# Attention output product moved ahead of the next pair's value unit and scores, with two heads buffers

## What was changed

The call of the output product moves from behind the scores of pair n to the head of pair n, ahead of its input transposes, value unit and scores. The product is still that of pair n-2, whose heads the attend of the step before has made. `oT` becomes two buffers that alternate from pair to pair. Count and size of the instructions stay as they were.

```diff
-        oT = sb("oT", [P, H // 2, P])
+        oT = [sb(f"oT{i}", [P, H // 2, P]) for i in range(2)]
...
-            def heads_unit(gr, name):
+            def heads_unit(gr, name, par):
...
-                act.activation(oT[:, :, S * b:S * b + S], ring[gr.bank(name)].rearrange("p (j q) -> p j q", q=S),
+                act.activation(oT[par][:, :, S * b:S * b + S], ring[gr.bank(name)].rearrange("p (j q) -> p j q", q=S),
                                ACT.Copy).then_inc(act_ev, 1)
...
                         for b in range(2):
-                            heads_unit(gr, f"O{i}{b}")
+                            heads_unit(gr, f"O{i}{b}", 1 - par)
...
-            def project(n, taken):
+            def project(n, par, taken):
...
-                    last = pe.matmul(o_ps[:, 0:D], oT[:, j, :], wo_s[:, j, :], start=(j == 0), stop=(j == H // 2 - 1))
+                    last = pe.matmul(o_ps[:, 0:D], oT[par][:, j, :], wo_s[:, j, :], start=(j == 0), stop=(j == H // 2 - 1))
...
                 for i in range(GP):
                     n, par = GP * g + i, i % 2
+                    if not (first and i < 2):
+                        project(n - 2, par, gr.done(f"O{i - 1}1", 0) if i else kept.done("O31", 0))
                     if f"P{i}" in gr.order:
                         input_unit(gr, f"P{i}", g + i // 2, 1 - i // 2)
...
                     keyed = not (last and i >= 2)
-                    if not (first and i < 2):
-                        project(n - 2, gr.done(f"O{i - 1}1", 0) if i else kept.done("O31", 0))
                     if keyed:
```

More of the change, by code:

```diff
@@ L874, in _ @@
             for b in range(2):
-                heads_unit(tail, f"O0{b}")
+                heads_unit(tail, f"O0{b}", 1)
             hidden(0, 0)
@@ L1170, in _ @@
             rows_t(0, 0, s_ps[0])
-            project(NP - 2, group_of(NG - 1, last=True).done("O31", 0))
+            project(NP - 2, 0, group_of(NG - 1, last=True).done("O31", 0))
             for t in range(2):
@@ L1176, in _ @@
             up(0, 0, s_ps[1])
-            project(NP - 1, tail.done("O01", 0))
+            project(NP - 1, 1, tail.done("O01", 0))
             rows_t(1, 1, bank[1])
```

## The program it belongs to

```python
def attention(x, ctx, Wq, Wk, Wv, Wo, bo):
    q, k, v = split_heads(layernorm(x) @ Wq), split_heads(ctx @ Wk), split_heads(ctx @ Wv)
    dots = einsum('bhid,bhjd->bhij', q, k) * 64 ** -0.5
    attn = softmax(where(mask | causal, -big, dots))
    heads = einsum('bhij,bhjd->bhid', attn, v)
    return merge_heads(heads) @ Wo + bo

x = x + attention(layernorm(x), ctx, ...)
x = x + mixture_of_experts(layernorm(x))     # router, top 2 of 8, gelu, weighted sum
```

## Where the time went without the edit

| | |
|---|---|
| median of 3 runs | 1026.58 us |
| profiled execution, its own time | 1026.38 us |
| its span | 1024.6 us |
| mean granted TensorE clock, share of full | 0.942 |
| TensorE matmul busy | 899.4 us (88%) |
| VectorE busy | 731.3 us (71%) |
| ScalarE busy | 613.5 us (60%) |
| GpSimd busy | 488.9 us (48%) |

### One profiled run, no edit

One profiled execution on the slowest core, in us unless ns is written; L12 is line 12 of the kernel. 1 busy time (PEld: TensorE's weight loads), 2 busy tenths in 40 slices (PEclk: granted clock), 3 DMA queues, 4 the chain that ended last, 5 costly groups with the idle time before them and its releaser, 6 DMA issues. The chain is left out here.

```text
span 1024.6 us, 35806 instructions
## 1 busy us (share of the span) xinstructions
PE 899.4 (88%) x13368; PEld 785.7 (77%) x13368; DVE 731.3 (71%) x2243; ACT 613.5 (60%) x1317; POOL 488.9 (48%) x605
## 2 busy tenths in 40 slices
PE   8999999999999999999999999999888677778870
PEld 6888888888888888888888888888767556667660
DVE  5887777777788677877777888776567654446674
ACT  6676765766576666766675676566345324345563
POOL 3833543436354343536444353624345655555662
PEclk9999999999999999999999999999888878879895
DMA  9001010101101010100101010001022332225656
GB/s 291 20 23 31 16 35 8 36 5 39 31 13 33 8 36 5 36 20 26 31 11 36 6 36 10 27 12 32 28 64 79 102 86 71 78 74 153 183 180 203
DMA packets 55669, 56.71 MB, mean 55 GB/s; under 512 B 7335, under 2 KB 48593, under 8 KB 55601
## 3 DMA queue, kind: packets, MB, share of 16 engines
q1 hardware_dynamic: 46651, 37.94, 12.9%
q0 software_dynamic: 8640, 17.84, 5.2%
q10 hardware_dynamic: 310, 0.08, 0.1%
HBM read 32.62 MB, written 23.23 MB: 55 GB/s over the span
## 5 line engine op out<-in xcount | busy, mean ns | idle before, releaser
L900 PE MATMUL bank<-in_h,Ah 128*128 128x256 f32 x654 | 212.8, 325 | 21.4 <-DVE Al L1574 16.6
L770 ACT ACTIVATE pr<-pr 128x512 f32<-128x512 f32 x128 | 80.4, 628 | 227.0 <-DVE pr L1275 227.0
L699 POOL DMA_INDIRECT mixed<-kf,ix_i x142 | 140.5, 990 | 112.8 <-DVE ix_i L1591 68.9
L723 ACT ACTIVATE kf<-bank 128x512 f32<-128x512 f32 x256 | 156.6, 612 | 9.4 <-PE bank L904 5.0
L900 PEld LDWEIGHTS bank<-in_h,Ah 128*128 128x128 f32 x654 | 128.8, 197 | 30.1 <-DVE Al L1574 21.0
L604 POOL DMA_INDIRECT slots<-zrow,slot_ix x120 | 125.2, 1043 | 44.9 <-issue 28.9
L904 PE MATMUL bank<-in_h,Al 128*128 128x256 f32 x512 | 145.0, 283 | 0.0
L1273 DVE TENSOR_REDUCE mx<-bank 128x8 f32<-128x512 f32 x128 | 87.8, 686 | 80.1 <-PE bank L1031 80.0
L901 PE MATMUL bank<-in_l,Ah 128*128 128x256 f32 x512 | 144.6, 282 | 0.0
L1015 PE MATMUL bank<-wo_s,oT 128*128 128x128 f32 x1024 | 133.9, 285 | 0.6 <-ACT oT L765 0.6
L539 POOL TENSOR_TENSOR idle_p<-half 128x1 f32<-128x1 f32 x121 | 29.5, 247 | 215.4 <-DVE slot_ix L1366 174.1
(11 more groups left out here) (192 smaller groups left out, 1976.7 us busy)
## 6 DMA issues: line engine op xcount, KB each, us to landing
kf<-slots SPq DMA_DIRECT2D x71, 130.0 KB
kf<-mixed SPq DMA_DIRECT2D x12, 512.0 KB
xs<-in_x_dram SPq DMA_DIRECT2D x16, 256.0 KB
c_in<-in_ctx_dram SPq DMA_DIRECT2D x16, 256.0 KB
out_dram<-xs SPq DMA_DIRECT2D x16, 256.0 KB
mixed<-kf,ix_i POOLq DMA_INDIRECT x142
vf<-mixed SPq DMA_DIRECT2D x4, 512.0 KB
slots<-zrow,slot_ix POOLq DMA_INDIRECT x120
```

The costliest lines, as they stand in the source:

```text
L699: pool.indirect_dma_start(out=mixed, out_offset=bass.IndirectOffsetOnAxis(ap=ix_i[buf][:, j:j + 1], axis=0), in_=y_sb[buf][:, j, :], in_of ...
L723: act.activation(kfs[par][:, 2 * u:2 * u + 2, :], ring[gr.bank(name)].rearrange("p (h t) -> p h t", h=2), ACT.Copy).then_inc(act_ev, 1)
L770: act.activation(by_seq(par, t), by_seq(par, t), ACT.Exp).then_inc(exped, 1)
L900: pe.matmul(ps, lh, rh, start=True, stop=False)
```

## A guess before measuring

The prediction took ScalarE's queue from softmax to heads copies, then product, value unit and scores, as the bound: 12.89 us a pair against 11.3, 99 us over 62 pairs, giving 1126 us; a few microseconds more made 1132 us, range 1095 to 1190.

## On the chip

Change in run time: +13.0%.

The kernel became slower: 1161.22 us (median of 10 runs, 1150.15 to 1173.97) against 1026.04 us for the kernel before (10 runs, 1018.53 to 1032.08). The ratio is 1.1301, with a 95% interval of 1.1253 to 1.135; it is worked out from the runs at most 1.5% above the fastest of their kernel, and is a little under the quotient of the two medians. The profiled execution of the changed kernel took 1169.53 us (span 1167.7 us), 8 us above the median, and its mean granted clock, 0.927, is lower than in most of the other runs (0.928 to 0.938 in nine of eleven).

The account below looks back on a forecast made before the run.

Parts of the forecast that it names:

- TensorE stands at least 1.3 us a pair for two copies behind attend: Product behind attend: TensorE waits from 423.93 to 425.22 for both heads copies, at least 1.3 us a pair, 80 us over 62.
- ScalarE's queue from the softmax on becomes the path: Attention pair: ScalarE's in-order queue, ending 8.87 us after the scores, sets the pace; TensorE's keys, transposes and attend fit inside.
- The queue starts with the first exp half and runs on without a gap: ScalarE after the scores: first exp waits until 417.86, then the queue runs almost without a gap to 425.22.
- 12.89 us a pair, plus a few microseconds for the transposes and the routing's copy: Pair length: 8.87 queue + 2.05 product + 1.97 value unit and scores, against 11.3 us today; a few microseconds more on top.
- The clock only as a risk, in the range and not in the sum: If 2 us idle a pair lowers the clock, product, value unit and scores take up to twice as long: 1180 us or more.
- The second heads buffer buys nothing: Alternating heads buffers: no gain, because TensorE's own order already keeps product and next attend apart.
- Freed engines might absorb the idle: Strongest way to not slower: earlier product frees VectorE and ScalarE, time stays near 1025 us; within 1%: 4%, faster: 2%.

## Afterwards

### Why the prediction came out right in sign and path, and 29 us low

The kernel became slower by 13.0% (1161 us; forecast 1132 us, range 1095 to 1190 us). **The main cause is the wait of the output product for the heads copies, which are the end of a ScalarE queue that the softmax starts.** At the new place, with that wait taken away (the product reading heads of one pair earlier, which gives a wrong result), the kernel took only 1.024 times the time before. With the wait, and the clock held up by six matmuls on constants in it, it took 1.113 times. That is 0.089, about 91 us of the 135. The second and third terms are the place itself (0.024, 25 us) and the clock (0.017, 18 us).

- *TensorE stands at least 1.3 us a pair for two copies behind attend.* Right as a floor for the pairs in which nothing else stands there. Measured is 1.7 to 1.8 us in three pairs of four, and 0.9 us in the fourth, where the router's logits (1.06 us) stand between attend and product: 95.1 us on the page against 0.6 before. It is more than 1.3 us because ScalarE was further behind: its heads copies started 0.53 us after the end of attend (453.68 and 453.15), where they had started 0.15 us after it.
- *ScalarE's queue from the softmax on becomes the path.* Right, and shown apart from the fixed 1.3 us: with the copies of values, keys and transposes ahead of the exponentials, the wait filled in both kernels and TensorE's program the same, 59 us came back (1.1128 to 1.0552), while the same reorder moved the kernel before by nothing (1.0001).
- *The queue starts with the first exp half and runs on without a gap.* Right for this kernel: the second exp half follows the copy of K0 directly. What the prediction did not have is a second way through that is nearly as long, by VectorE's four passes of 0.69 us over the scores to the second exp half. With only the copies of V0 and K0 put ahead of the first exp half, no time came back (1.139 times the time before, against 1.130). The second half then waited for VectorE, the queue was only 0.2 us shorter, and the clock took that gain and more: 30 of the 62 products were lengthened, where it had been 20.
- *12.89 us a pair, plus a few microseconds for the transposes and the routing's copy.* The path was sized nearly right. The changed kernel has 13.5 us a pair; without the 27.9 us by which its products were lengthened it has 13.0, and with the filled wait 13.1. The pair before was 11.2 us over the whole stage rather than 11.3, so the path costs 1.8 us times 62, 112 us, where the forecast had 106. (The terms above for the wait and the place, 91 and 25 us, are this path and the 4 us or so that the six matmuls cost of themselves.)
- *The clock only as a risk, in the range and not in the sum.* This is the term that was mis-sized. In 20 of the 62 pairs the clock fell to its lower level, 1.2 GHz, right under the product, which then took 3.3 to 3.8 us instead of 2.05. Value unit and scores behind it ran at full clock again, so it was not all three that the clock lengthened. The mean clock was 0.96 between 100 and 880 us, where it had been 0.99 between 100 and 740 us. With six matmuls on constants put into each wait, the whole took 18 us less (1.113 times the time before, against 1.130). What the engine did before the clock fell was one part-idle stretch: 0.43 us of waiting in the value unit, 1.16 us of attend in 64 small matmuls, 1.7 us of nothing. It stood ahead of 47 of the 62 products, and 19 of these were lengthened; what decides between them is open. Of the 15 with the router's logits in the wait only the last was lengthened. The Trainium skill, page "TensorE: Matmul & The Clock Gate", section "HAM oscillation — how this bites in real kernels", describes matmul groups with waits for data between them, longer waits than here, each group starting at the lower clock again. The trace agrees for 19 products, and not for the 28 others that follow the same wait at 2.05 us.
- *The second heads buffer buys nothing.* Right: the kernel with the two buffers alone took 0.9989 times the time before.
- *Freed engines might absorb the idle.* They did not. VectorE and ScalarE waited longer for the next scores: the first exp's idle rose from 227.0 to 288.8 us and the maximum's from 80.1 to 155.7 us on the two pages.

The forecast had 106 us in its likeliest case, and 135 us were measured. The clock is some 22 us of the 29 us between them: the 18 us that came back, and about 4 us that the six matmuls cost in some 15 pairs where the router's logits already filled the wait (an estimate from 13.6 us between two products there, against 13.4). The lengthened products, 27.9 us in an execution 8 us above the median, bear that out. The rest, some 6 us, comes to about the 0.1 us by which the pair before was shorter than the forecast took it to be.

ScalarE could not take the heads copies first. In the changed kernel they ran from 453.68 to 454.82, directly behind mask copies, keys and the value copy, while the banks they read were complete at 453.15. The Trainium skill, page "TensorE: Matmul & The Clock Gate", section "Architectural detail: the array is 16× 32×32, not 1× 128×128", states that ScalarE and VectorE take their instructions strictly first in, first out. The trace agrees by the 0.53 us between those two times.

### What to carry to other kernels

An instruction that stands between two others may be cover for two waits at once: here the product covered VectorE's and ScalarE's softmax while the value unit and scores covered the copies that the product reads. Before moving work on the bound engine, take the distance from its last result to the end of the other engines' queue (8.87 us here) and compare it with the work that will be left in between; that sum (12.89 us), and not the two copies alone, came within some 1% of the pair at full clock (13.0 us). Then look for a second way that is nearly as long: here it took the gain from a reorder that shortened the first. Last, ask whether the new idle brings the clock down; if such a wait cannot be avoided, spare matmuls in it can cost less than the idle (18 us less here).

### What was not expected of the hardware

- The clock fell although TensorE never stood longer than 1.82 us in these waits. In 452 to 454 us it was counted busy for 1.16 us, nearly all of it with 64x64 matmuls, and in 454 to 458 the clock was at 0.66 and then 0.50. In 28 of the 47 pairs with this stretch a product at full clock followed.
- Six bf16 matmuls of 128x512 filled 1.47 us of each wait and kept the clock at 0.99, so adding work made the kernel 18 us faster.
- The reorder that put two copies ahead of the first exp shortened the pairs without a lengthened product a little (12.3 us between products at 404.58 and 416.86, against 12.4 to 12.5 for the same kind of pair in the changed kernel) and still lost time: 30 of its 62 moved products were lengthened, not 20, and its mean clock was 0.94. Why its clock fell more often is open.
